# Second convolution: complex sums and the determinant accumulated by TensorE, step factor a group ahead

**Profiler page.** The page is one execution under the profiler, slowest core; times in us unless marked ns, Lnnn a source line. Parts: engine busy times, 40 slices in busy tenths (PEclk is TensorE's granted clock), DMA queues, the critical chain, the costliest instruction groups (busy, mean ns, idle before and its releaser), DMA issues.

```text
span 1344.8 us, 24077 instructions
## 1 busy us (share of the span) xinstructions
PE 1068.4 (79%) x6309; PEld 805.4 (60%) x6309; DVE 1018.1 (76%) x1725; ACT 918.8 (68%) x1752; POOL 738.0 (55%) x833
## 2 busy tenths in 40 slices
PE   5999999997999989899977526686786778767534
PEld 4888888885777777777764324454454445445312
DVE  3766677653777677777646568999999999999983
ACT  3666666642788788887866956677767777776640
POOL 4333333322365555555442247878887887888701
PEclk9999999986999899998977855767667676676657
DMA  3222222222344334443329011222222222228400
GB/s 79 47 60 62 62 62 62 62 48 53 69 108 95 76 89 92 94 94 78 71 57 150 6 33 40 55 60 50 47 55 62 47 47 62 55 47 133 80 10 7
DMA packets 331060, 86.28 MB, mean 64 GB/s; under 512 B 325979, under 2 KB 330633, under 8 KB 331017
## 3 DMA queue, kind: packets, MB, share of 16 engines
q1 hardware_dynamic: 329784, 85.13, 29.4%
q0 software_dynamic: 512, 0.53, 0.2%
q10 hardware_dynamic: 720, 0.12, 0.0%
HBM read 60.30 MB, written 25.43 MB: 64 GB/s over the span
## 4 chain that ended last, share of the span: by engine, by line
PE 46%; ACT 18%; DVE 16%; issue 10%; POOL 6%; ACTq 1%; DMA 1%; DVEq 0%; POOLq 0%; SPq 0%
PE bank L743 9%; PE bank L722 8%; PE bank L910 7%; DVE bank L1581 4%; PE bank L689 3%; ACT L1097 3%; ACT L1096 3%; PE bank L732 3%; DVE zone L1584 3%; PE bank L708 3%; PE bank L653 3%; PE bank L699 2%; PE bank L719 2%; DVE bank L1584 2%; PE bank L905 2%
## 5 line engine op out<-in xcount | busy, mean ns | idle before, releaser
L522 POOL TENSOR_TENSOR zone<-zone 128x512 f32<-128x512 f32 x128 | 136.3, 1065 | 187.2 <-ACT zone L968 178.2
L515 POOL TENSOR_TENSOR zone<-zone 128x512 f32<-128x512 f32 x128 | 139.9, 1093 | 89.2 <-DVE zone L1372 73.8
L532 POOL TENSOR_TENSOR zone<-zone 128x512 f32<-128x512 f32 x64 | 81.2, 1269 | 188.2 <-DVE zone L1407 188.2
L910 PE MATMUL bank<-Wgblk,zone 128*128 128x128 f32 x768 | 179.3, 407 | 0.0
L910 PEld LDWEIGHTS bank<-Wgblk,zone 128*128 128x128 f32 x768 | 154.6, 299 | 37.3 <-issue 37.3
L722 PE MATMUL bank<-zone 64*128 64x128 f32 x1024 | 150.7, 288 | 0.0
L722 PEld LDWEIGHTS bank<-zone 64*128 64x128 f32 x1024 | 126.0, 191 | 37.9 <-issue 37.9
L743 PE MATMUL bank<-zone 128*128 128x64 f32 x1024 | 134.6, 290 | 10.3 <-ACT zone L1021 10.3
L743 PEld LDWEIGHTS bank<-zone 128*128 128x128 f32 x1024 | 132.1, 209 | 11.3 <-ACT zone L1021 11.3
L653 PE MATMUL bank<-ident,zone 128*128 128x128 f32 x384 | 67.1, 303 | 73.6 <-ACT zone L986 35.5
L1384 DVE TENSOR_REDUCE zone<-zone 128x8 f32<-128x512 f32 x128 | 86.9, 679 | 50.6 <-ACT zone L958 50.4
(11 more groups left out here) (215 smaller groups left out, 2620.2 us busy)
## 6 DMA issues: line engine op xcount, KB each, us to landing
zone<-in_x SPq DMA_DIRECT2D x192, 128.0 KB, 2.4
zone<-x_d SPq DMA_DIRECT2D x128, 128.0 KB, 2.4
head_d<-zone SPq DMA_DIRECT2D x64, 128.0 KB, 2.0
zone<-head_d SPq DMA_DIRECT2D x64, 128.0 KB, 2.5
x_d<-zone SPq DMA_DIRECT2D x64, 128.0 KB, 2.1
out<-zone SPq DMA_DIRECT2D x64, 128.0 KB, 2.1
zone<-in_L_ffn_weight SPq DMA_DIRECT2D x8, 512.0 KB
A<-in_L_ffn_weight SPq DMA_DIRECT2D x4, 512.0 KB
```

The costliest lines, as they stand in the source:

```text
L515: nc.gpsimd.tensor_tensor(flat(r.dst[m]), flat(r.src[m]), across(r.stats[m][:, 1, :]), ALU.subtract)\
L522: nc.gpsimd.tensor_tensor(flat(r.dst[m]), flat(r.dst[m]), across(r.stats[m][:, 4, :]), ALU.mult)\
L910: mm = nc.tensor.matmul(o[:, c], xT[m][:, c], Wgblk[:, w, :], start=False, stop=i == G - 1)
```

**Starting point.**

| | before |
|---|---|
| median of 3 runs | 1347.38 us (1340.26 to 1348.76) |
| profiled execution, its own time | 1346.58 us |
| its span in the trace | 1344.8 us |
| mean granted clock of TensorE, whole span | 0.823 |
| busy over the span: PE, DVE, ACT, POOL | 79%, 76%, 68%, 55% |
| 900 to 1000 us (second convolution): PE, DVE, ACT, POOL busy us of 100 | 74.78, 94.18, 74.95, 80.68 |
| the same stretch, granted clock | 0.70 |

**Computes.**

```python
forget_gate = sigmoid(x_ri @ Wf + bf + 2.0)
input_gate = sigmoid(x_ri @ Wi + bi)
delta = softplus(x_ri @ Wd + bd) * 0.1
Bx_r = Br * x_r - Bi_ * x_i
Bx_i = Br * x_i + Bi_ * x_r
inp_r = delta[..., :c] * input_gate[..., :c] * Bx_r
inp_i = delta[..., c:] * input_gate[..., c:] * Bx_i
...
def step(h_state, _):
    h_r, h_i = h_state
    Ah_r = Ar * h_r - Ai * h_i
    Ah_i = Ar * h_i + Ai * h_r
    return ((fg_r * Ah_r + inp_r, fg_i * Ah_i + inp_i), None)
...
(h_r, h_i), _ = jax.lax.scan(step, h0, None, length=T)      # T = 16
...
x = x + L1_conv(ln_c(x))
t = t + L1_ffn(ln_t(t))
```

**Patch.** Four things. The complex sums of the input products and of the own products, and the difference behind the determinant, become TensorE matmuls of the product tiles with the identity and a negated identity, accumulated in PSUM; GpSimd's and VectorE's combinations of them go. GpSimd's order in a step becomes input products of the next group, then own products of this one. The step factor `m0` is made at the end of the step before, and the first two gate projections wait for ScalarE's read of their banks only. VectorE's scaled logits go straight to the `logits` tile, the gate bias is added later, on the eight best values, and ScalarE's copy goes; the logarithm of the determinant moves to the end of ScalarE's step before.

```diff
@@ GpSimd
-                if st.on():
-                    pool.wait_ge(s["vector_did"], v_did(st, "u"))
-                    ...
-                        nc.gpsimd.tensor_tensor(by_image(m_[i]), plane(p, st), u[:, :, :, h], ALU.mult)\
-                            .then_inc(s["own_did"], 1)
                 if st.on(1):
                     ...
                     if st.on(0):
-                        pool.wait_ge(s["ahead_did"], ahead_did(st, "bx_i"))
-                    if st.on(-1):
-                        pool.wait_ge(s["vector_did"], v_did(st, "ua", -1))
+                        pool.wait_ge(s["bx_ps"], st.group() + 1)
                     for i, (p, h) in enumerate(((Bre, re), (Bim, im), (Bre, im), (Bim, re))):
                         nc.gpsimd.tensor_tensor(by_image(n_[i]), plane(p, st, 1), xr[:, :, :, h], ALU.mult)\
                             .then_inc(s["ahead_did"], 1)
-                    pool.wait_ge(s["ahead_did"], ahead_did(st, "m2", 1))
-                    nc.gpsimd.tensor_tensor(bx[m][:, :, re], n_[0], n_[1], ALU.subtract).then_inc(s["ahead_did"], 1)
+                if st.on():
+                    pool.wait_ge(s["vector_did"], v_did(st, "u"))
+                    ...
+                        nc.gpsimd.tensor_tensor(by_image(m_[i]), plane(p, st), u[:, :, :, h], ALU.mult)\
+                            .then_inc(s["own_did"], 1)
+                if st.on(1):
                     pool.wait_ge(s["ahead_did"], ahead_did(st, "m4", 1))
-                    nc.gpsimd.tensor_tensor(bx[m][:, :, im], n_[2], n_[3], ALU.add).then_inc(s["ahead_did"], 1)
@@ TensorE
+            def complex_sum(products, done):
+                for half, w, v, first in ((re, negated, 1, True), (re, ident, 0, False), (im, ident, 2, True), (im, ident, 3, False)):
+                    mm = nc.tensor.matmul(big[:, :, half], w[:, :], products[v], start=first, stop=not first)
+                mm.then_inc(s[done], 1)
+
             def gates(st, k):
                 ...
-                if st.on(k - 1):
-                    pe.wait_ge(s["soft"], st.group(k))
                 for w in range(3):
+                    if st.on(k - 1):
+                        pe.wait_ge(s["soft" if w == 2 else "grown"], st.group(k))
             ...
             def conv1(st):
+                if st.on():
+                    if st.on(-1):
+                        pe.wait_ge(s["vector_did"], v_did(st, "ua", -1))
+                    pe.wait_ge(s["ahead_did"], ahead_did(st, "d"))
+                    nc.tensor.matmul(beta, ident[:, :], tr[st.slot()], start=True, stop=False)
+                    nc.tensor.matmul(beta, negated[:, :], de[st.slot()], start=False, stop=True).then_inc(s["det_ps"], 1)
+                    if st.on(-1):
+                        pe.wait_ge(s["rows_new"], NG + st.group())
+                    pe.wait_ge(s["ahead_did"], ahead_did(st, "m4"))
+                    complex_sum(n_, "bx_ps")
                 if st.on(-1):
                     ...                      (transposes of the new rows, of the input, and the centring)
+                if st.on():
+                    pe.wait_ge(s["own_did"], own_did(st, "p4"))
+                    complex_sum(m_, "mu_ps")
+                if st.on(-1):
                     pe.wait_ge(s["tsqT"], g + 1)
                     ...                      (gate logits, then gates(st, 2))
@@ ScalarE
                 if st.on():
-                    act.wait_ge(s["vector_did"], v_did(st, "V2"))
+                    act.wait_ge(s["vector_did"], v_did(st, "p4"))
                     square(quad, V2)
-                    act.wait_ge(s["vector_did"], v_did(st, "D"))
-                    nc.scalar.activation(inv, inv, ACT.Ln, bias=2.0, scale=-2.0).then_inc(s["lnd"], 1)
             ...
-                if st.on(-2):
-                    copy_logits(st, -2, 2)
             ...
                     square(d2, de[m])
+                    act.wait_ge(s["det_ps"], st.group(1) + 1)
+                    nc.scalar.activation(inv, beta, ACT.Ln, bias=2.0, scale=-2.0).then_inc(s["lnd"], 1)
@@ VectorE
                 if st.on():
-                    ...
-                    stt(big, gl[m][:, 2], 0.1, gl[m][:, 1], ALU.mult, ALU.mult)
-                    after("m0")
-                    dve.wait_ge(s["ahead_did"], ahead_did(st, "bx_i"))
-                    tt(u, big, u, ALU.mult)
                     squared("t2")
                     dve.wait_ge(s["ahead_did"], ahead_did(st, "d"))
                     stt(V2, d_, -2.0, quad, ALU.mult, ALU.add)
-                    tt(inv, t_, d_, ALU.subtract)
                     after("V2")
+                    dve.wait_ge(s["lnd"], st.group() + 1)
                     tt(pw, t_, V2, ALU.mult)
                 if st.on(3):
                     sums(st, 3, 2, INPUT)
                 if st.on():
+                    dve.wait_ge(s["soft"], st.group() + 1)
+                    dve.wait_ge(s["bx_ps"], st.group() + 1)
+                    if st.on(-1):
+                        dve.wait_ge(s["rows_new"], NG + st.group(-1) + 1)
+                    tt(u, big, m0, ALU.mult)
             ...
-                    V.tensor_tensor(scaled, psV[:, 0:G * P // 2], rstd_e, ALU.mult).then_inc(s["scaled"], 1)
+                    V.tensor_tensor(to, psV[:, 0:G * P // 2].rearrange("p (g i) -> p g i", g=G),
+                                    rstd_e.rearrange("p (g i) -> p g i", g=G), ALU.mult).then_inc(s["logits"], 1)
             ...
+                    tt(pair(gf), pair(gl[m][:, 0]), both(beta), ALU.mult)
                     after("a0")
                     tt(pw, pw, a0, ALU.subtract)
-                    after("a")
-                    tt(pair(ua), pair(u), both(pw), ALU.mult)
-                    tt(pair(big), pair(gl[m][:, 0]), both(beta), ALU.mult)
             ...
+                if st.on():
+                    after("a")
+                    tt(pair(ua), pair(u), both(pw), ALU.mult)
+                if st.on(1):
+                    dve.wait_ge(s["gates"], g + 1)
+                    dve.wait_ge(s["limited"], g + 1)
+                    V.scalar_tensor_tensor(out=m0, in0=z, scalar=0.1, in1=gl[k][:, 1], op0=ALU.mult, op1=ALU.mult)\
                         .then_inc(s["soft"], 1)
                 if st.on():
-                    dve.wait_ge(s["own_did"], own_did(st, "p4"))
-                    tt(mu[:, :, re], m_[0], m_[1], ALU.subtract)
-                    tt(mu[:, :, im], m_[2], m_[3], ALU.add)
-                    after("mu_i")
-                    tt(big, big, mu, ALU.mult)
+                    after("gf")
+                    dve.wait_ge(s["mu_ps"], st.group() + 1)
+                    tt(big, gf, big, ALU.mult)
                     after("hb")
                     tt(big, big, ua, ALU.add)
```

More of the change, by code:

```diff
@@ L113, in program @@
         ones = sb("ones", [P, P])
+        negated = sb("negated", [P, P])
         centred = sb("centred", [P, P])
@@ L187, in program @@
         gl = [carve(3, K, C) for _ in range(2)]
-        bx = [carve(K, C) for _ in range(2)]
-        mu, ua = carve(K, C), carve(K, C)
+        bx = carve(K, C)
+        gf, ua, m0 = carve(K, C), carve(K, C), carve(K, C)
         m_, n_ = ([carve(K, CH) for _ in range(4)] for _ in range(2))
         tr, de = ([carve(K, CH) for _ in range(2)] for _ in range(2))
-        d2, d4, d8, V2, V4, V8, inv, y_, a0 = (carve(K, CH) for _ in range(9))
+        d2, d4, d8, V4, V8, inv, y_, a0 = (carve(K, CH) for _ in range(8))
+        V2 = bank[:, 6, K * C // 2:].rearrange("p (k c) -> p k c", k=K)
         big = psR.rearrange("p (k c) -> p k c", k=K)
@@ L195, in program @@
         pw, beta = (psCo[:, i * K * CH:(i + 1) * K * CH].rearrange("p (k c) -> p k c", k=K) for i in range(2))
-        rstd_e, scaled = carve(G * P // 2), carve(G * P // 2)
+        rstd_e = carve(G * P // 2)
         tsqT = tsq.rearrange("p k c -> p (k c)")
@@ L216, in program @@
         pack = carve(2 * TOP + 2)
-        top = pack[:, 0:TOP]
+        top = carve(TOP)
         nmax = carve(1)
@@ L268, in program @@
             "skip_ps", "skip", "comb_ps", "hid", "w2_ps", "xb", "rows_new", "tT_ps", "tT", "logits_ps", "logits",
-            "centred_ps", "tsqT", "ln_e", "rstd_e", "scaled", "gates_ps", "grown", "logged", "gates", "soft", "negated", "lnd", "inv", "bias", "vector_did", "ahead_did", "own_did", "squared",
+            "centred_ps", "tsqT", "ln_e", "rstd_e", "det_ps", "bx_ps", "mu_ps", "gates_ps", "grown", "logged", "gates", "limited", "soft", "negated", "lnd", "inv", "bias", "vector_did", "ahead_did", "own_did", "squared",
             "ew_in", "cand", "ffn_v", "ffn_a", "ffn_t", "gathered", "scattered")}
@@ L296, in across @@
             return v.unsqueeze(2).broadcast_to([P, K, n])
-        V_OPS = ("m0", "u", "V2", "D", "p4", "V4", "p8", "V8", "p16", "x", "y", "nb", "b", "a0", "a", "ua", "gf",
-                 "mu_r", "mu_i", "hb", "h")
-        AHEAD = ("m1", "m2", "m3", "m4", "bx_r", "bx_i", "s", "ff", "t", "d")
```

(74 more changed lines are left out.)

**Predicted.** The prediction took a new TensorE-GpSimd loop as the bound, 15.4 us at full clock against 14.6; with some half clock 16.9 us a group, +2.3 x 31 = +70 us, about 1415 us. It named 1400 us, 1335 to 1460.

**Outcome.** Slower: a run takes 7.8% more time than it did.

| | before | after |
|---|---|---|
| median, measured side by side | 1346.22 us (1340.26 to 1348.76) | 1450.91 us (1450.02 to 1457.96) |
| ratio, 95% interval | | 1.078 [1.074, 1.082] |
| span of the profiled execution | 1344.8 us | 1447.9 us |
| mean granted clock, whole span | 0.823 | 0.893 |
| busy over the span: PE, DVE, ACT, POOL | 79%, 76%, 68%, 55% | 79%, 65%, 62%, 47% |

The changed kernel is 7.8% slower, and its granted clock is higher. The length of a group is the distance of one instruction from the first to the last of 32 groups, divided by 31: the limit of the softplus before (809.0 to 1268.6 us), the determinant's first matmul after (811.6 to 1379.1 us). The difference, 3.48 us x 31 = 108 us, covers the whole loss of 105 us.

What follows compares the result with a forecast made beforehand.

Steps and rivals of the forecast that it cites:

- What VectorE sheds: Second convolution: VectorE's three 128x256 combinations in SBUF, two own sums and the determinant, go, 2.3 us of a group.
- What the added matmuls cost: Second convolution, TensorE: ten 128x256 fp32 matmuls more per group, 4.3 us in all at full clock or 8.5 at half.
- The new loop: Second convolution: GpSimd's eight products (5.9 us), then TensorE's work (9.3 us), 15.4 us with hand-overs against 14.6; VectorE waits.
- The clock: TensorE's granted clock: 0.87, a quarter of the time at half clock, giving a mean group of 16.9 us.
- The sum: Second convolution: +2.3 us x 31 = +70 us, everything else staying, about 1415 us; a clock nearer full gives 1370.
- The other side: Second convolution: full clock and overlapping GpSimd products let a group follow VectorE's 12.2 us, 1273 us; faster by over 1%: 0.20.

**Why the prediction was right about the direction and too low in size.**

The main cause of the measured outcome: TensorE, which takes its instructions in order, stands 3.7 us in each group ahead of the own sums, waiting for GpSimd's own products, with the gate projections and the determinant queued behind; the clock falls from 1.00 to 0.50 in that wait. With GpSimd's own products put ahead of its input products, as they were before the change, and nothing else altered, the kernel took 1317.46 us against 1450.91; with two gate projections put ahead of the own sums, 1324.33 us. With unused matmuls put into the wait, which mends the clock alone, it took 1390.90 us: the clock is some half of the loss, and the longer round the other half.

- **What VectorE sheds.** Forecast 2.3 us a group. Its busy time fell from 13.98 to 11.39 us a group (282.86 and 186.68 us of the 300 us from 900 to 1200 us, times 14.83 and 18.31 over 300), 2.6 us. That is about as forecast, and in this kernel it was worth nothing, as it came back as waiting.
- **What the added matmuls cost.** Forecast 0.43 us for one of 128x256 in fp32 at full clock, 0.85 at half. Four took 1.74 us at full clock, 0.43 each, and 3.43 to 3.8 us behind the wait, 0.86 to 0.95 each. This held.
- **The new loop.** Forecast: input sums, eight products, own sums, logits, gates, determinant, input sums, 15.4 us at full clock, and VectorE waits for it. The links are there, with one more among them. At full clock, with fourteen unused matmuls in the wait, it measured 16.39 us. The missing 1.0 us is the step that failed: "The input sums free the product tiles; GpSimd then makes four input products". GpSimd first does a scaling of 1.04 us that itself waits on the chain, as ScalarE's small operations ahead of it stand behind its logarithm of the determinant. So the products began 1.1 us after the input sums ended, not at once, as the 0.2 us for all hand-overs had it. The other links came to 15.4 us, against 15.2: products 5.6 (5.9 forecast), own sums 2.0 (1.7), logits 1.0 (1.1), gates 4.2 (3.9), determinant 0.86, input sums 1.74. The place of the scaling is read from the timeline; no run took it out of the round.
- **The clock.** Forecast 0.87 in this stage, a quarter of the time at half clock and 1.5 us for it (16.9 less 15.4). The rows show 0.86 to 0.88 and it costs 1.92 us (18.31 less 16.39). The mean was right and its price 0.4 us too low: 1.5 us is about what a quarter of the time at half clock costs if it is spread over the round in proportion to TensorE's work, but the traces put the fall in one fixed place. It begins in the wait and lasts through own sums and logits, all of them on the loop.
- **The sum.** +2.3 us x 31 = +70 us was forecast, which gave 1415 us, and 1400 us was named; it was +3.48 us x 31 = +108 us, and 1450.91 us. The group after was 18.31 us and not 16.9: 1.0 us more for the round, mostly the scaling, and 0.4 for the clock. The group before was 14.83 us and not 14.6, which takes 0.2 off the difference again.
- **The other side.** That a group might follow VectorE's 12.2 us if GpSimd's products overlapped TensorE's work: with either order mended, GpSimd's or TensorE's, the clock is 1.00 or 0.98, but a group is 13.9 or 14.2 us. With GpSimd's order mended the rows show why: own products, own sums, logits, gate projections, determinant, ScalarE's small operations and the scaling still follow one another, 13.9 us together. What is left of the change is a gain of some 2% (1317.46 us against 1343.14 measured beside it), which the order of the work hid behind a loss of 8%. Which part of the change gives it, the work taken off VectorE or the clock (0.70 before, 1.00 here), no run separates.

The Trainium skill ("TensorE: Matmul & The Clock Gate", section "Step-by-step: what each phase is for") states that TensorE pulls weight loads ahead, while the matmuls themselves stay in program order. The traces agree on the order of the matmuls: behind the own sums in the program, the first two gate projections were ready for the last 2.5 us of a wait of 3.8 us and did not start, and moved ahead of them they ran in it.

**What to carry to other kernels.**

When work moves to an engine that works in order, write down the round that the new wait closes, with all that stands behind it in the queue of every engine in the round, small operations included, not just the busy time added and removed. Put the wait behind work that is ready, or have the producer make the awaited tiles first: here either gave over 120 us without taking one instruction away. Where TensorE must wait as long as here, 3.7 us each round, price the work right behind the wait at half clock.

**What the runs showed of the hardware.**

- In a wait of 3.7 us the clock came down from 1.00 to 0.50 and stayed there for the next 5.6 us. In the two kernels with a mended order, whose longest waits in a group were 0.9 to 1.1 and 1.3 us, it was 1.00 and 0.98 on the mean. With VectorE making the own sums, and waits of 1.8 us, it was 0.94; in the kernel before, with waits of 1.1 to 1.6 us on the mean in three places of a group, the longest 3.4, it was 0.70. Fourteen bf16 matmuls that nothing uses, put in the wait of 3.7 us, held 1.00 and bought 60 us.
- VectorE's two-input operation with both inputs in SBUF took 0.77 us on the mean at 128x256 in the kernel before, against 0.41 to 0.43 us for the same shape with an input in PSUM. In the last group of the kernel before, with GpSimd idle, two of them took 0.75 us together; beside GpSimd's products, 1.96 us:

```profile
1032.64 1.96 DVE L1581 TENSOR_TENSOR zone<-zone 128x256 f32<-128x256 f32 x2
...
1282.46 0.75 DVE L1581 TENSOR_TENSOR zone<-zone 128x256 f32<-128x256 f32 x2
```

  The Trainium skill ("SBUF — State Buffer", section "SBUF: two separate sides") describes a port pair that GpSimd and a VectorE operation with two SBUF inputs take in turns, whole instructions at a time; these two lines agree. By these two lines some 0.4 us of the 0.77 is waiting for GpSimd, an estimate.
